# A two-stage convolution and expert kernel: gates spread by DMA reads through a ring of tiles

## The diff under test

Per pair, TensorE transposes the gates once (f32), ScalarE copies them to SBUF, SyncE's queue writes the 128 x 128 tile to DRAM, waits for it, and reads each expert's row of 1024 gates back into 64 partitions at once (twice, once for either parity of the token), into a ring of seven 128 x 1024 tiles, in which VectorE multiplies in place. The normalised rows are held in PSUM (`hat1_to_psum`). Each expert then works as four matmuls of 64 x 64 weights on a quarter of TensorE's array. ScalarE's queue issues the loads of x and the stores. The DRAM copy for the tail holds normalised rows only; the tail gathers x rows from the output by 16 more indirect reads. The diff, cut:

```diff
 # SyncE, per pair
+            def ring_entry(m, t, par):
+                q, n = t - L_EXPERT, (par - L_EXPERT) % 2
+                ...
+                j = ENTRIES * q + m                  # ENTRIES = 9: the bias's gates and eight experts; RING = 7
+                tile, rows = ring[j % RING], gate_mem[n].rearrange("(e f b) s -> e f (b s)", e=N_E, f=2)
+                wait(sp, s_ex, j - RING + 1)
+                for f in range(2):
+                    count, src = (N_E, rows[:, f, :]) if m == 0 else (C, rows[m - 1, f:f + 1].to_broadcast([C, PAIR_COLS]))
+                    sp.dma_start(tile[C * f:C * f + count, :, :].rearrange("p b s -> p (b s)"), src
+                                 ).then_inc(s_ring[j % RING], 16)
             def iteration(t, par):
+                    sp.wait_ge(s_gate_c, q + 1)
+                    wait(sp, s_ex, ENTRIES * (q - 1))
+                    sp.dma_start(gate_mem[n], gate_c[:, :]).then_inc(s_gate_mem, 16)
+                    sp.wait_ge(s_gate_mem, 16 * (q + 1))
+                for m in range(ENTRIES):
+                    ring_entry(m, t, par)
 # GpSimd: gates
-                copies = [gate_part[:, :, n::PARTS, :] for n in range(PARTS)]
-                ... (five operations that split the gates into bf16 parts)
+                gp.tensor_tensor(gate_tok[:, :, :, :], by_expert(gate), by_expert(rest), ALU.add
+                                 ).then_inc(s_gate_tok, 1)
 # ScalarE
-                for p in range(2):
-                    for copy in range(2):
-                        nc.scalar.activation(halves(dup_c[n][p][C * copy:C * copy + C, :, :], hb),
-                                             turn_ps[hb][C * p:C * p + C, :], ACT.Copy).then_inc(s_dup_c, 1)
+                nc.scalar.activation(halves(hat1_c, hb), turn_ps[hb], ACT.Copy).then_inc(s_dup_c, 1)
+            def hat1_to_psum(t, par):
+                ...
+                act.wait_ge(s_dup_c, 2 * (q + 1))
+                wait(act, s_z, N_E * q)
+                for hb in range(2):
+                    nc.scalar.activation(banks[:, 2 + hb, :], halves(hat1_c, hb), ACT.Copy).then_inc(s_hat1_ps, 1)
+            ... (x_load, x3_store, hat3_store: the loop's other DMAs, issued in ScalarE's order)
 # VectorE: scaled(k), one instruction of 1024 columns where there were two of 512
-                    nc.vector.tensor_tensor(z_half[(2 * k + p) % Z_BUFS][:, :], g_ps[p], halves(dup_c[n][p], k // EPAIRS),
-                                            ALU.mult).then_inc(s_z, 1)
+                dve.wait_ge(s_hat1_ps, 2 * (q + 1))
+                dve.wait_ge(s_ring[j % RING], 16 * ring_loads(j))
+                z = ring[j % RING][:, :, :].rearrange("p b s -> p (b s)")
+                nc.vector.tensor_tensor(z, hat1_ps, z, ALU.mult).then_inc(s_z, 1)
 # TensorE
+            def four_tiles(weights, rows, tile, **flags):
+                for f in range(2):
+                    for hb in range(2):
+                        last = mm(ffn_ps[f][C * hb:C * hb + C, :], weights[C * f:C * f + rows, :],
+                                  halves(tile[C * f:C * f + rows, :, :], hb), tile_position=(C * f, C * hb),
+                                  skip_group_check=True, **flags)
+                return last
-                    mm(g_ps[p], sel, gate_c[n][:, HALF * hb:HALF * hb + HALF], start=True, stop=True
-                       ).then_inc(s_g, 1)
-                    mm(ffn_ps[hb][C * p:C * p + C, :], expert_pair_w[:, a, :], z_half[(2 * k + p) % Z_BUFS][:, :],
-                       start=False, stop=(a == EPAIRS - 1), skip_group_check=True).then_inc(s_ex, 1)
+                four_tiles(expert_w2[:, k, :], C, ring[(ENTRIES * q + 1 + k) % RING], start=False, stop=(k == N_E - 1)
+                           ).then_inc(s_ex, 1)
                 conv(0, 0, (0, 1), t, par)
+                gate_turn(t, par)                    # was behind conv(0, 0, (4,)); all gate_spread calls are gone
                 carry_turn(1, s_x3, t, par)
```

More of the change, by code:

```diff
@@ L32 @@
 EPAIRS = N_E // 2
[L33 to L34 removed]
+RING = 7
+ENTRIES = N_E + 1
 PARTS = 3
[L36 to L37 removed]
 E2, HID, K8 = 32, 256, 8
@@ L90, in build @@
         expert_rank = sb("expert_rank", [P, N_E])
[L91 to L96, removed]
+        gate_tok = sb("gate_tok", [P, N_E, 2, B])
+        gate_c = sb("gate_c", [P, P])
+        tail_ids = gate_c[:, :].rearrange("p (n b k) -> p n b k", n=2, b=B)
         gate_tile = sb("gate_rows", [P, P])
@@ L120, in build @@
         carry = [[row_tile(6 + 2 * l + n) for n in range(2)] for l in range(2)]
-        dup_c = [[pair_tile(10 + 2 * n + p) for p in range(2)] for n in range(2)]
+        hat1_c = pair_tile(10)
+        ring = [pair_tile(11 + n) for n in range(3)] + [sb(f"gates{n}", [P, B, P]) for n in range(RING - 3)]
         y_c = [row_tile(14 + l) for l in range(2)]
@@ L206, in build @@
         conv_ps = [banks[:, n, :].rearrange("p (b j) -> p b j", b=B) for n in range(2)]
-        g_ps = [banks[:, 2 + n, :] for n in range(2)]
+        hat1_ps = banks[:, 2:4, :].rearrange("p a n -> p (a n)")
         ffn_ps = [banks[:, 4 + n, :] for n in range(2)]
@@ L251, in build @@
         s_gp = sem("s_gp")
-        s_gate_part = sem("s_gate_part")
+        s_gate_tok = sem("s_gate_tok")
         s_gate_ptr, s_gate_c = sem("s_gate_ptr"), sem("s_gate_c")
-        s_g, s_z, s_ex = sem("s_g"), sem("s_z"), sem("s_ex")
+        s_gate_mem = sem("s_gate_mem")
+        s_ring = [sem(f"s_ring{n}") for n in range(RING)]
+        s_hat1_ps = sem("s_hat1_ps")
+        s_z, s_ex = sem("s_z"), sem("s_ex")
         s_ffn_c, s_ffn_tr = sem("s_ffn_c"), sem("s_ffn_tr")
@@ L262, in build @@
         s_sel, s_pool = sem("s_sel"), sem("s_pool")
-        s_gathered = [sem(f"s_gathered{g}") for g in range(BG)]
+        s_gathered, s_x_gathered = [sem(f"s_gathered{g}") for g in range(BG)], sem("s_x_gathered")
         s_early_ix, s_early_neg, s_early_sum = sem("s_early_ix"), sem("s_early_neg"), sem("s_early_sum")
@@ L342, in _ @@
                                      ).then_inc(dma_sem["w_conv"], 16)
[L343 to L346, removed]
+            for f in range(2):
+                sp.dma_start(router_sb[C * f:C * f + C, N_E * f:N_E * f + N_E], router_w).then_inc(dma_sem["w_small"], 16)
+            for f in range(2):
+                sp.dma_start(expert_w2[C * f:C * f + C, :, :], expert_w.rearrange("e c n -> c e n")
+                             ).then_inc(dma_sem["w_expert"], 16)
+                sp.dma_start(bias_rows[C * f:C * f + N_E, :], expert_b).then_inc(dma_sem["w_expert"], 16)
             sp.dma_start(router_bias[:, :], router_b.rearrange("(a e) -> a e", a=1).to_broadcast([P, N_E])
@@ L354, in _ @@
             sp.dma_start(b2_rows[:, :], weight2[:, HID, :]).then_inc(dma_sem["w_gate"], 16)
+            def ring_entry(m, t, par):
+                q, n = t - L_EXPERT, (par - L_EXPERT) % 2
+                if not runs(q):
+                    return
+                j = ENTRIES * q + m
+                tile, rows = ring[j % RING], gate_mem[n].rearrange("(e f b) s -> e f (b s)", e=N_E, f=2)
+                wait(sp, s_ex, j - RING + 1)
+                for f in range(2):
+                    count, src = (N_E, rows[:, f, :]) if m == 0 else (C, rows[m - 1, f:f + 1].to_broadcast([C, PAIR_COLS]))
+                    sp.dma_start(tile[C * f:C * f + count, :, :].rearrange("p b s -> p (b s)"), src
+                                 ).then_inc(s_ring[j % RING], 16)
             def iteration(t, par):
-                q, n = t - L_X3, (par - L_X3) % 2
+                q, n = t - L_GATE, (par - L_GATE) % 2
                 if runs(q):
-                    sp.wait_ge(s_x3, 2 * (q + 1))
-                    sp.dma_start(out_pairs[q], x3_t[n][:, :, :]).then_inc(s_stored[n], 16)
-                    for p in range(2):
[L361 to L371, removed]
+                    sp.wait_ge(s_gate_c, q + 1)
[4 more added lines that the diff above has]
+                    ring_entry(m, t, par)
             all_iterations(iteration)
+            sp.wait_ge(s_x3, 2 * PAIRS)
+            sp.wait_ge(s_hat[3], PAIRS)
             sp.dma_start(w1_sb[:, :, :], weight1.rearrange("e d h -> d e h")).then_inc(dma_sem["w_tail"], 16)
@@ L419, in centre @@
                 if l == 3:
-                    wait(gp, s_kept_hat, 32 * q)
+                    wait(gp, s_kept_hat, 16 * q)
                 gp.tensor_tensor(ln_out(l, n), tok(ln_source(l, n)), spread_over(ln_mean[l][:, :], C),
@@ L437, in gates @@
                 first, second, gate, rest = rl[2], rl[5], rl[6], rl[7]
-                by_batch = lambda ap: ap.rearrange("p (b f) e -> p b (f e)", f=2)
-                steps = 6
+                steps = 2
                 gp.wait_ge(s_share, q + 1)
@@ L445, in gates @@
                 gp.wait_ge(s_gp, steps * q + 2)
-                wait(gp, s_gate_ptr, 2 * q)
-                copies = [gate_part[:, :, n::PARTS, :] for n in range(PARTS)]
[L449 to L462, removed]
```

(139 more changed lines are left out.)

104 lines of the change are left out of this document (32 added, 72 removed).

## The computation

```python
x = x + conv_scan(_ln_c(x), conv0)        # scan over the 64 rows: new = row + relu(conv1d(carry)), 9 taps
t = tokens(x)
t = t + ffn_top2(_ln_t(t))                # router: top 2 of 8 experts, 64x64 each
x = x + conv_scan(_ln_c(x), conv1)
t = tokens(x)
t = t + moe_topk(_ln_t(t))                # 32 gates x 256 sequences, softmax over 1024 tokens, top 8 tokens
...
def ffn_top2(x):
    probs = softmax(x @ router_w + router_b)
    top_p, top_i = top_k(probs, 2); top_p = top_p / sum(top_p)
    out = einsum('bnd,edc->bnec', x, expert_w) + expert_b
    return sum of top_p * out[top_i]
```

## The kernel as it stood

| | before |
|---|---|
| median of 3 | 1474.38 us |
| profiled execution, its own time | 1473.69 us |
| its span | 1472.0 us |
| TensorE / VectorE / ScalarE / GpSimd busy | 88% / 80% / 40% / 47% |
| granted TensorE clock, mean | 0.953 |
| `scaled` products (L776), 512 of them | 683 ns each |
| `dup_evac` copies (L559), 256 of 64 partitions | 592 ns each |
| DMA over the span | 74.9 MB, mean 51 GB/s |

### Its profile

The page is one execution under the profiler, slowest core; times in us unless marked ns, Lnnn a source line. Parts: engine busy times, 40 slices in busy tenths (PEclk is TensorE's granted clock), DMA queues, the critical chain, the costliest instruction groups (busy, mean ns, idle before and its releaser), DMA issues.

```text
span 1472.0 us, 18607 instructions
## 1 busy us (share of the span) xinstructions
PE 1299.4 (88%) x5834; PEld 597.0 (41%) x5834; DVE 1178.3 (80%) x2620; ACT 584.1 (40%) x1118; POOL 686.7 (47%) x673
## 2 busy tenths in 40 slices
PE   2687999999999999999999999999999999885044
PEld 1333344444444444444444444444444444332023
DVE  2467788888888888888889988888888988762984
ACT  1333344444444444444444444444443454422210
POOL 1334454455455555455445545545554454332154
PEclk9899999999999999999999999999999999998557
DMA  1000112222221222222211122222212211114500
GB/s 50 15 18 17 29 43 54 58 58 58 58 58 47 54 58 58 58 58 58 58 46 47 40 56 58 58 58 58 51 50 58 58 44 43 43 45 103 116 24 15
DMA packets 208768, 74.90 MB, mean 51 GB/s; under 512 B 138493, under 2 KB 208189, under 8 KB 208669
## 3 DMA queue, kind: packets, MB, share of 16 engines
q1 hardware_dynamic: 207389, 72.10, 19.8%
q0 software_dynamic: 1024, 1.57, 0.3%
q10 hardware_dynamic: 256, 0.03, 0.0%
HBM read 22.84 MB, written 50.86 MB: 50 GB/s over the span
## 4 chain that ended last, share of the span: by engine, by line
PE 29%; issue 28%; POOL 27%; DVE 12%; ACT 3%; SPq 1%; POOLq 0%; DMA 0%; DVEq 0%; ACTq 0%
PE banks L1142 11%; PE banks L1239 8%; POOL hat_tiles L429 7%; PE banks L1116 4%; POOL hat_tiles L421 4%; POOL hat L421 4%; POOL hat L429 4%; DVE z_half L776 3%; PE banks L1228 3%; POOL gate_part L452 2%; ACT pair_tiles L559 2%; POOL gate_part L458 2%; POOL gate_part L461 1%; POOL ln_mean L413 1%; POOL rl L454 1%
## 5 line engine op out<-in xcount | busy, mean ns | idle before, releaser
L1142 PE MATMUL banks<-pair_tiles,conv_w 128*128 128x512 f32 x1260 | 618.2, 599 | 9.4 <-DVE pair_tiles L763 8.0
L776 DVE TENSOR_TENSOR z_half<-banks,pair_tiles 128x512 f32<-128x512 f32 x512 | 328.1, 683 | 80.4 <-PE banks L1228 80.2
L1142 PEld LDWEIGHTS banks<-pair_tiles,conv_w 128*128 128x128 f32 x1260 | 219.2, 192 | 184.6 <-issue 146.8
L1239 PE MATMUL banks<-z_half,expert_pair_w 128*64 128x512 f32 x1024 | 251.3, 610 | 2.1 <-DVE z_half L776 2.1
L429 POOL TENSOR_TENSOR hat<-hat,ln_rstd 128x1024 f32<-128x1024 f32 x64 | 121.7, 1902 | 213.2 <-DVE ln_rstd L744 213.2
L413 POOL TENSOR_TENSOR ln_mean<-ln_sum,one_over_c 128x16 f32<-128x16 f32 x128 | 28.3, 221 | 341.0 <-DVE ln_sum L723 341.0
L731 DVE TENSOR_REDUCE ln_var<-square 128x16 f32<-128x1024 f32 x128 | 155.2, 1213 | 19.4 <-ACT square L532 19.2
L1228 PE MATMUL banks<-gate_c,spread 128*128 128x512 bf16 x512 | 158.1, 386 | 11.5 <-DVE z_half L776 11.2
L559 ACT ACTIVATE pair_tiles<-banks 64x512 f32<-64x512 f32 x256 | 151.5, 592 | 23.4 <-PE banks L1116 14.8
L429 POOL TENSOR_TENSOR hat_tiles<-hat_tiles,ln_rstd 128x1024 f32<-128x1024 f32 x64 | 121.6, 1901 | 12.1 <-DVE ln_rstd L744 12.1
L537 ACT ACTIVATE ln_dev<-ln_var,eps 128x16 f32<-128x16 f32 x128 | 39.4, 308 | 216.2 <-DVE ln_var L731 215.4
(11 more groups left out here) (186 smaller groups left out, 1516.6 us busy)
## 6 DMA issues: line engine op xcount, KB each, us to landing
pair_tiles<-in_x SPq DMA_DIRECT2D x32, 512.0 KB, 5.1
out_x<-x_t SPq DMA_DIRECT2D x32, 512.0 KB, 3.3
kept_rows<-x_t SPq DMA_DIRECT2D x64, 256.0 KB, 4.8
kept_rows<-hat SPq DMA_DIRECT2D x64, 256.0 KB, 3.5
pair_tiles<-in_L_ffn_weight SPq DMA_DIRECT2D x1, 2080.0 KB
conv_w<-in_L_conv_W SPq DMA_DIRECT2D x4, 80.0 KB, 2.4
bias_rest<-in_L_ffn_expert_b ACTq DMA_DIRECT2D x16, 2.0 KB
conv_w<-in_L_conv_W SPq DMA_DIRECT2D x4, 64.0 KB, 2.5
```

The costliest lines, as they stand in the source:

```text
L776: nc.vector.tensor_tensor(z_half[(2 * k + p) % Z_BUFS][:, :], g_ps[p], halves(dup_c[n][p], k // EPAIRS), ALU.mult).then_inc(s_z, 1)
L1142: last = mm(conv_ps[l][:, :, lo:hi], conv_w[l][:, tap, :], src[:, :, lo + d:hi + d], start=(i == 0), stop=(i == len(SHIFTS) - 1))
L1239: mm(ffn_ps[hb][C * p:C * p + C, :], expert_pair_w[:, a, :], z_half[(2 * k + p) % Z_BUFS][:, :], start=False, stop=(a == EPAIRS - 1), skip ...
```

## Timing with the edit

New time over old: 1.0312, so slower.

| | before | after |
|---|---|---|
| median | 1474.98 us (4 runs) | 1519.5 us (1517.94 to 1527.07, 4 runs) |
| profiled execution, its own time | 1473.69 us | 1520.04 us |
| its span | 1472.0 us | 1518.3 us |
| granted TensorE clock, mean | 0.953 | 0.901 |

The kernel became slower: 1.0312 times the time before, 95% interval 1.0296 to 1.0329. The forecast was 1414 us, 1380 to 1470.

What follows compares the result with a forecast made beforehand. It took the order of TensorE's work as the bound: 38.8 - 4.1 + 1.1 = 35.8 us, 37.2 us a pair with engines locking. Saving 1.8 us, 32 times, gives 58 us, plus some 3 us at the start: 1414 us, 1380 to 1470.

Steps and rivals of the forecast that it cites:

- its base of 39 us a pair: Steady loop before the change: one pair of rows takes 39 us, with TensorE busy for 38.8 of it.
- TensorE would need 35.8 us a pair: TensorE's work in the loop after the change: 38.8 - 4.1 + 1.1 = 35.8 us a pair.
- The order of TensorE's work is the bound.: Steady loop: TensorE, busy 38.8 of 39 us a pair, sets the time; VectorE stands 6 us behind it.
- Two full engines in fixed orders lock each other a little: I take 37.2 us.: Loop after the change: TensorE and VectorE hold each other up, so a pair takes 37.2 us, 1.8 saved.
- VectorE's wait for the reads: Gates through DRAM within the pair: VectorE may wait 1 to 2 us for the first product.
- The reads keep up.: Gate reads from DRAM, 4 MB a pair: 41 us without overlap, but overlapping and in longer packets, expected to keep up.
- The start gets 3 us shorter, the end stays.: Outside the steady loop: the kernel's start shortens by some 3 us and its end is unchanged.
- The ways to the other side: Cases in which the kernel gets slower, at 1660 us or 1540 us; slower was given 0.19 in all.
- quarters that don't overlap: Expert and bias matmuls: no overlap by rows, nine groups take 18 us, pair 45 us, kernel 1660 us; no separate chance.
- reads that fall behind: Gate reads from DRAM: only they fall behind, at 41 us a pair, kernel 1540 us; no separate chance.

## Review

### Why the prediction was wrong

The main cause: the change takes work from TensorE beside a chain over VectorE and GpSimd that keeps its length, so TensorE stands 2.22 us in every pair from 200 us on ahead of the turn (the transposes) of the first convolution's normalised rows, and behind that gap its granted clock falls to the lower level, 1.2 GHz, in 23 stretches of 137 us of the loop. The pair of rows took 40.1 us instead of 38.8 us, and the kernel 1519.5 us instead of 1475.0 us. Filling the gap with dead matmuls of the whole array kept the clock up and gave 1467.3 us, 0.5% under the kernel before: without the low clock there would have been a small gain. Moving the bias and the first expert into the gap gave 1444.2 us.

The forecast's pair was 35.8 us of TensorE's work and 1.4 us of waits; measured were 35.4 us of work, 2.7 us of waits and 2.0 us more, nearly all from the low clock. Also, its base of 39 us a pair was 0.2 us too long. Over 31 steps that is 95 of the 105 us between forecast and result; the rest is the loop's start and end.

- **TensorE would need 35.8 us a pair** (the spreading products gone, nine groups of quarter-array matmuls instead). Right within 0.4 us: in a pair at full clock it was 38.1 us less 2.7 us of waits, 35.4 us. Four matmuls on the quarters of the array overlap: a group takes 0.94 us, as long as one matmul of the whole array over 512 columns (1.88 us for two), where 1.0 us was taken. The Trainium skill (TensorEngine Tiling (Array Packing), Gotcha 1: PSUM Pressure) says that different row tiles write to different PSUM banks and can't use one bank at the same time; the kernel gives the two row halves a bank each, and the trace agrees that they then run together.
- **"The order of TensorE's work is the bound."** This is where the reading of the profile failed first. TensorE was busy for 38.8 of 39 us, but a loop over several engines, hardly shorter, lay under that. With the spreading products of the kernel before cut to 32 of 512 columns, and nothing else changed, TensorE was busy 2.0 us a pair less, and a pair went only from 38.80 to 38.59 us.
- **"Two full engines in fixed orders lock each other a little: I take 37.2 us."** This is the step that failed, in place and in size. 1.4 us were allowed for waits, on VectorE's account. Measured were 2.7 us of waits with the clock up, 2.2 of them for GpSimd (the chain of adds, sum, centring and scaling takes 10.2 us before and 10.3 us after), and nearly 2.0 us of low clock, which the forecast didn't have at all. VectorE's wait for the reads, for which 1 to 2 us were allowed, was 18 us in all, 0.6 us a pair. With the bias and the first expert moved ahead of the waiting turn, the pair took 37.7 us, 0.5 us from the forecast.
- **The reads keep up.** Right. With the experts' reads cut to an eighth of their bytes the kernel took 1523.3 us, no less than with all of them (1519.5 us). The load of x landed in 11.6 us instead of 5.1 us, and that cost nothing: with the short reads it landed in 4.4 us, and the time didn't fall.
- **The start gets 3 us shorter, the end stays.** Both missed: the first router copy came 0.8 us earlier; the end of the loop, from the last router copy to the last logits' product, took 4.6 us longer, and the tail behind that product 2.9 us longer (115.3 against 112.4 us).
- **The ways to the other side** that were named, quarters that don't overlap and reads that fall behind, didn't come about. The way it took wasn't named.

On the clock: the lower level followed the gap in the trace, behind 19 of 27 gaps from 200 us on, and of two runs with dead work of about the same length at the same place, that with two matmuls of 128 rows kept the clock (4 stretches, 14 us) and that with eight of 8 rows didn't (19 stretches, 113 us, 1508.6 us). The Trainium skill (TensorE: Matmul & The Clock Gate, What's actually happening) says: "the default state is throttled, and activity releases the throttle." The run with the matmuls of 128 rows agrees with that; in the one with 8 rows TensorE was busy for 1.95 us in the same place, and the clock was low nearly as often as with no work there.

What stays open: why the same gap brings the clock down in some pairs and not in others, which engines besides GpSimd close the loop of 38.6 us in the kernel before with its spreading cut, and what it gives to put GpSimd's scaling of the waiting tile ahead of its centring of x1, and VectorE's inverse for it ahead of the add of x1. By the kernel's code only these two orders tie the waiting turn to that add. None of this was tried.

### What to carry to other kernels

An engine that is busy for 99% of a loop may still be only one of two limits: before work is taken from it, follow each of its waits back through the other engines, with the work that stands beside that chain removed; if the chain is longer than what is left, the gain ends there. Then put work that is already ready into the new gap: this change lost 3% with the bias and the first expert behind the turn and won 2% with them ahead of it. Ask also whether the chain is one of data or only of the order in which each engine was told to work. And count a gap on TensorE twice, once as time and once for the clock behind it.

### What the runs showed of the hardware

Behind a gap of 2.22 us on TensorE, once a pair, the granted clock fell to its lower level in 19 pairs of 27 (kernel after, 200 to 1260 us). With waits spread in pieces of at most 0.7 us (in the pair looked at, kernel before with its spreading products cut) it stayed up from 200 to 1250 us. Dead matmuls of 8 rows in that gap left 19 low stretches (113 us) between 100 and 1260 us, those of 128 rows 4 (14 us).

In the tail, one multiplication of VectorE with two inputs in SBUF took 6.02 us instead of 0.68 us, while GpSimd ran 16 small multiplications without a pause for 6.66 us (timeline of the kernel after, VectorE and then GpSimd, and last the kernel before, VectorE and GpSimd):

```profile
1478.34 6.02 DVE L1080 TENSOR_TENSOR logits<-gates,sel_prob 128x512 f32<-128x512 f32 x1
...
1486.76 0.68 DVE L1080 TENSOR_TENSOR logits<-gates,sel_prob 128x512 f32<-128x512 f32 x1
```

```profile
1477.98 6.66 POOL L491 TENSOR_TENSOR logits<-logits,before 128x128 bf16<-128x128 bf16 x16
```

```profile
1413.94 3.17 DVE L1054 TENSOR_TENSOR square<-hat_tiles,sel_prob 128x512 f32<-128x512 f32 x1
...
1413.83 3.57 POOL L492 TENSOR_TENSOR logits<-logits,before 128x128 bf16<-128x128 bf16 x8
```

In the kernel before the same thing met an earlier multiplication, beside a run of 8: 3.17 us, where it takes 0.68 us in the kernel after. The 16 more gathers had pushed GpSimd's run of 16 to where the later multiplication stands. 5.3 us more there less 2.5 us here is 2.8 of the 2.9 us by which the tail grew. This was read from the traces and not tried.
